# Adjacency block with hi/lo splits: the last pair of batches handled batch by batch

## The diff under test

Only the last pair and the convolutions of the pair before are affected; the loop is left as it is.

- TensorE: the four attention products of the pair before stand ahead of the grams, which they alternated with until now. The last pair's spreads of squares and norms, K turning and scaling go batch by batch. V chunks 0 to 2 stand ahead of the turns of batch 0, V chunk 3 ahead of those of batch 1. The convolutions of both pairs stand at the end, those of the pair before first.
- The mix of the two kernels is no longer made on VectorE: ScalarE scales both, and TensorE adds them in PSUM as it turns them (16 turns in place of 8).
- The last pair's convolution is accumulated onto the attention product in the same PSUM bank. GpSimd adds the bias to x apart, into the free x tile (`out_last`), and one VectorE addition of bank and tile makes the output.
- Two convolution results of the pair before are copied from PSUM by ScalarE and added by GpSimd. h, its split parts and the outputs of the last pair have tiles of their own.
- Stores of both pairs go out in another order.

The diff, cut to its core:

```diff
+        ATTEND_LAST = [(flat(gram[1][1]), ("y_lin", GP, LAST, 2)), (ring_bank("v_lo", 1), ("v_lo", C, LAST, 2)),
+                       (flat(rows), ("kl_sum", C, LAST, NC)), (flat(gram[0][0]), ("kT_lo", GP, LAST, 1))]
+        CONVOLVE_BEFORE = [(flat(gram[0][1]), ("kl_sum", C, LAST, C)), (ring_bank("v_lo", 2), ("v_lo", C, LAST, 3)),
+                           (ring_bank("v_lo", 3), ("v_lo", C, LAST, 4)), (flat(gram[1][0]), ("kT_lo", GP, LAST, 2))]
+
+        last_sq = [rows[:, 0, :], gram[0][1][:, 0, :]]
+        last_rn = [rows[:, 0, :], gram[0][1][:, 1, :]]
+
+        x_last, out_last = x_in[LAST % 2], x_in[1 - LAST % 2]
+        h_last, h1s_last = q_sb, [y[a][:, 0] for a in range(2)]
 
...
+                before = LAST - 1
+
+                def store_last(made, n, q, c, src):
+                    sp.wait_ge(S[made], n)
+                    sp.dma_start(out_pairs[q][:, c, :], src[:, c, :]).then_inc(S[f"st_out_{c}"], 16)
+
+                store(before, 0)
+                store(before, 1)
+                store_last("late_out", 1, before, 2, x1)
+                store_last("last_out", 1, LAST, 0, out_last)
+                store_last("late_out", 2, before, 3, x1)
+                for c in (1, 2, 3):
+                    store_last("last_out", c + 1, LAST, c, out_last)
...
+            def spread_squares_last(b):
+                if b == 0:
+                    after(pe, "kl_sum", C, LAST - 1, C)
+                else:
+                    after(pe, "kl_mask", GP, LAST, 1)
+                    after(pe, "y_lin", GP, LAST, 1)
+                after(pe, "dg_g", C, LAST, NC * (b + 1))
+                spread(sq, "mm_bcg", last_sq, (b,))
+
+            def spread_norms_last(b):
+                after(pe, "sqb", 1, LAST, b + 1)
+                after(pe, "rn_ready", 1, LAST, b + 1)
+                spread(rn, "mm_bcl", last_rn, (b,))
+
+            def turn_k_last(b):
+
+                after(pe, "kg_scaled", C, LAST, NC * (b + 1))
+                after(pe, "kl_scaled", C, 0, NC * (b + 1))
+                for m in range(NC):
+                    for k in range(NC):
+                        dst = k_turned[b][:, m, k * P:(k + 1) * P]
+                        pe.transpose(dst, kg[b][:, k, m * P:(m + 1) * P], ident[:])
+                        mm = pe.matmul(dst, kl[b][:, k, m * P:(m + 1) * P], ident[:], is_transpose=True, start=False, stop=True,
+                                       skip_group_check=True)
+                mm.then_inc(S["mm_kt"], 1)
+
...
+            def convolve_last(j, passes):
+
+                b, m = divmod(j, NC)
+                after(pe, "x1_ready", C, LAST, j + 1)
+                for a, made in ((0, "h1_hi"), (1, "h1_lo")):
+                    after(pe, made, C, LAST, NC * (b + 1))
+                    for w, of in passes:
+                        if of == a:
+                            for t in range(NC):
+                                mm = pe.matmul(ATTEND_LAST[j][0], adj2[w][:, t, m * P:(m + 1) * P], h1s_last[a][:, NC * b + t, :],
+                                               start=False, stop=True, skip_group_check=True)
+                mm.then_inc(S["mm_l"], 1)
 
...
             def last_pair(passes):
+                before = LAST
                 project_y(LAST, L)
                 project_y(LAST, G, (0, 1, 2))
                 turn_k(LAST - 1)
                 project_y(LAST, G, (3,))
-                attend(LAST, (0,))
+                attend(before)
                 gram_products(LAST, 0)
-                attend(LAST, (1,))
-                gram_products(LAST, 1)
+                gram_products(LAST, 1, (0,))
                 mirror(LAST, 0)
-                attend(LAST, (2,))
+                gram_products(LAST, 1, (1,))
+                spread_squares_last(0)
                 mirror(LAST, 1)
-                attend(LAST, (3,))
                 project_v(LAST, (0,), False)
-                spread_squares(LAST)
+                spread_norms_last(0)
+                spread_squares_last(1)
                 project_v(LAST, (1,), False)
-                spread_norms(LAST)
-                project_v(LAST, (2, 3), False)
-                turn_k(LAST)
-                convolve(LAST, 0, passes)
-                attend(PAIRS, (0, 1))
-                convolve(LAST, 1, passes)
-                attend(PAIRS, (2, 3))
-                convolve(LAST, 2, passes)
-                convolve(LAST, 3, passes)
+                spread_norms_last(1)
+                project_v(LAST, (2,), False)
+                turn_k_last(0)
+                project_v(LAST, (3,), False)
+                attend(PAIRS, (0,))
+                turn_k_last(1)
+                attend(PAIRS, (1, 2, 3))
                 for j in range(C):
-                    convolve(PAIRS, j, passes)
+                    convolve(before, j, passes)
+                for j in range(C):
+                    convolve_last(j, passes)
...
-            def normalise_h1(q, cs=range(C), half=0):
-                after(act, "norm1", 1, q, half + 1)
-                if is_last(q):
-                    after(act, "mm_l", C, q - 1, cs[-1] + 1)
+            def normalise_h1(q, cs=range(C)):
+                after(act, "norm1", 1, q, 1)
                 for c in cs:
+                    act.activation(h1s[0][:, c, :], x1[:, c, :], ACT.Relu, bias=nm1[:, c:c + 1],
+                                   scale=rs1[:, c:c + 1]).then_inc(S["h1_hi"], 1)
+
+            def normalise_h1_last(b):
+                after(act, "norm1", 1, LAST, b + 1)
+                for c in range(NC * b, NC * b + NC):
                     h1 = dict(bias=nm1[:, c:c + 1], scale=rs1[:, c:c + 1])
-                    act.activation(h1s[0][:, c, :], x1_of(q)[:, c, :], ACT.Relu, **h1).then_inc(S["h1_hi"], 1)
-                    if is_last(q) and half == 0:
-                        act.activation(h[:, c, :], x1_of(q)[:, c, :], ACT.Relu, **h1).then_inc(S["h1_f"], 1)
+                    act.activation(h1s_last[0][:, c, :], x_last[:, c, :], ACT.Relu, **h1).then_inc(S["h1_hi"], 1)
+                    if b == 0:
+                        act.activation(h_last[:, c, :], x_last[:, c, :], ACT.Relu, **h1).then_inc(S["h1_f"], 1)
...
+            def copy_sq_last(b):
+                after(act, "mm_bcg", 1, LAST, b + 1)
+                act.activation(sq_b[:, b, :], last_sq[b], ACT.Copy).then_inc(S["sqb"], 1)
+
+            def scale_l_last(b):
+                after(act, "col_l", 4, LAST, 4 * (b + 1))
+                for k in range(NC):
+                    c = NC * b + k
+                    act.activation(kl[b][:, k, :], kl[b][:, k, :], ACT.Copy, scale=fac_l[:, c:c + 1]).then_inc(S["kl_scaled"], 1)
+
+            def stage_before(c):
+
+                after(act, "mm_l", C, LAST - 1, c + 1)
+                act.activation(h[:, c, :], CONVOLVE_BEFORE[c][0], ACT.Copy).then_inc(S["out_staged"], 1)
...
             def last_pair():
+                v_hi = lambda j: split_hi(LAST, "mm_v", "v_lo", v[0], "v_hi", (j,))
                 kernel_and_y(LAST)
-                copy_q(LAST, range(C))
-                split_hi(LAST, "mm_v", "v_lo", v[0], "v_hi", (0,))
-                copy_sq_rows(LAST)
-                for b in range(GP):
-                    clamp_distance(LAST, b)
-                    gauss(LAST, b)
-                split_hi(LAST, "mm_v", "v_lo", v[0], "v_hi", (1,))
-                normalise_h1(LAST - 1, (0,))
+                copy_q(LAST, (0,))
+                normalise_h1(LAST - 1, (0, 1))
+                copy_q(LAST, (1,))
+                normalise_h1(LAST - 1, (2, 3))
+                copy_q(LAST, (2, 3))
+                copy_sq_last(0)
+                clamp_distance(LAST, 0)
+                gauss(LAST, 0)
+                v_hi(0)
+                copy_sq_last(1)
                 scale_g(LAST, 0)
-                split_hi(LAST, "mm_v", "v_lo", v[0], "v_hi", (2,))
+                clamp_distance(LAST, 1)
+                scale_l_last(0)
+                gauss(LAST, 1)
+                v_hi(1)
+                v_hi(2)
+                kernel_hi(LAST, (0,))
                 scale_g(LAST, 1)
-                normalise_h1(LAST - 1, (1,))
-                split_hi(LAST, "mm_v", "v_lo", v[0], "v_hi", (3,))
-                kernel_hi(LAST)
-                normalise_h1(LAST - 1, (2, 3))
-                for b in range(GP):
-                    normalise_h1(LAST, (NC * b, NC * b + 1), half=b)
+                scale_l_last(1)
+                v_hi(3)
+                kernel_hi(LAST, (1,))
+                normalise_h1_last(0)
+                stage_before(2)
+                stage_before(3)
+                normalise_h1_last(1)
...
+            def factor_l_last(b):
+                at, n = slice(NC * b, NC * b + NC), 4 * b
+                after(dve, "kl_sum", C, LAST, NC * (b + 1))
+                dve.tensor_tensor(deg_l[:, at], rn[:, at], sum_l[:, at], ALU.mult).then_inc(S["col_l"], 1)
+                after(dve, "col_l", 4, LAST, n + 1)
```

(163 more changed lines are left out.)

16 lines of the change are left out of this document (10 added, 6 removed).

## What the kernel has to compute

```python
h = max(layernorm(x), 0)
z_l, z_g, v = h @ W_lang.T, h @ W_grav.T, h @ W_V.T
zn  = z_l / max(norm(z_l), EPS)
A_l = max(zn @ zn.T, 0) * not_eye
d2  = max(sq + sq.T - 2 * z_g @ z_g.T, 0)          # sq: row sums of z_g * z_g
A_g = exp(-d2 / (2 * sigma * sigma)) * not_eye
K_l, K_g = row_stochastic(A_l * adj), row_stochastic(A_g * adj)
K = w_l * K_l + (1 - w_l) * K_g                     # w_l = sigmoid(gate_logit)
x = x + (K @ v) @ W_O.T
h = max(layernorm(x), 0)
x = x + einsum('bnf,nm->bmf', h, adj * adj) + bias
```

## The kernel as it stood

| | before |
|---|---|
| time, median of 3 (us) | 836.61 (835.68 to 837.6) |
| the profiled execution's own time (us) | 838.5 |
| its span (us) | 836.4 |
| PE busy | 817.1 us, 98% |
| DVE busy | 614.1 us, 73% |
| ACT busy | 391.4 us, 47% |
| POOL busy | 252.0 us, 30% |
| mean granted clock of TensorE | 0.988 |
| PE busy in the last two of 40 slices, tenths | 7, 4 |
| granted clock in the last two slices, tenths | 8, 6 |

### One profiled run, no edit

How to read it: one execution, slowest core, us unless ns; L and a number is a source line. 1 busy time by engine, 2 the same in 40 slices (tenths; PEclk the granted TensorE clock), 3 DMA queues, 4 the chain that set the end, 5 groups by cost and what they waited for, 6 DMA issues and landing times.

```text
span 836.4 us, 12617 instructions
## 1 busy us (share of the span) xinstructions
PE 817.1 (98%) x3972; PEld 676.1 (81%) x3972; DVE 614.1 (73%) x1684; ACT 391.4 (47%) x699; POOL 252.0 (30%) x290
## 2 busy tenths in 40 slices
PE   8999999999999999999999999999999999999974
PEld 8888888888888888888888888888888888888852
DVE  5836868687777858777785867878586777958466
ACT  4735463554445355444536445353644535364242
POOL 1001151523424151342316134331513333151124
PEclk9999999999999999999999999999999999999986
DMA  8101003020200202020020202002020201101002
GB/s 277 52 0 51 1 1 101 1 101 0 87 14 6 94 0 100 0 100 0 16 84 0 100 0 100 0 26 74 0 100 0 100 0 48 52 0 51 1 0 102
DMA packets 22323, 38.53 MB, mean 46 GB/s; under 512 B 2464, under 2 KB 4768, under 8 KB 22304
## 3 DMA queue, kind: packets, MB, share of 16 engines
q1 hardware_dynamic: 22304, 38.28, 13.3%
HBM read 21.50 MB, written 16.78 MB: 46 GB/s over the span
## 4 chain that ended last, share of the span: by engine, by line
PE 95%; DVE 3%; ACT 1%; issue 1%; POOL 0%; DVEq 0%; POOLq 0%
PE ring L253 38%; PE gram L253 21%; PE ring L329 9%; PE gram L329 5%; PE gram L331 4%; PE ring L331 4%; PE gram L357 3%; PE gram L309 2%; PE gram L386 2%; PE rows L364 2%; PE gram L285 1%; PE ring L309 1%; DVE st L711 1%; PE rows L482 0%; PE ring L274 0%
## 5 line engine op out<-in xcount | busy, mean ns | idle before, releaser
L562 ACT ACTIVATE q_sb<-gram 128x512 f32<-128x512 f32 x64 | 38.0, 594 | 161.3 <-PE gram L253 161.3
L253 PE MATMUL ring<-w_vo_hi,hT_hi 128*128 128x512 f32 x256 | 105.1, 411 | 0.0
L689 DVE TENSOR_TENSOR v_lo<-ring,v_hi 128x512 fp32r<-128x512 f32 x64 | 44.2, 690 | 76.7 <-ACT v_hi L523 76.7
L253 PE MATMUL ring<-w_vo_half,hT_lo 128*128 128x512 f32 x256 | 100.5, 393 | 0.0
L253 PE MATMUL ring<-w_vo_lo,hT_hi 128*128 128x512 f32 x256 | 100.4, 392 | 0.0
L253 PE MATMUL gram<-y_hi,hT_hi 128*128 128x512 f32 x256 | 99.7, 389 | 0.0
L253 PE MATMUL gram<-y_hi,hT_lo 128*128 128x512 f32 x256 | 99.6, 389 | 0.0
L253 PE MATMUL gram<-y_lo,hT_hi 128*128 128x512 f32 x256 | 99.6, 389 | 0.0
L523 ACT ACTIVATE y_hi<-ring 128x512 fp32r<-128x512 f32 x86 | 50.9, 593 | 72.9 <-PE ring L331 62.9
L815 DVE SCALAR_TENSOR_TENSOR h1s_lo<-h,h1s_hi 128x512 fp32r<-128x512 f32 x64 | 45.5, 715 | 49.4 <-POOL h L199 49.1
L1024 POOL TENSOR_SCALAR c_ve<-mv 128x4 f32<-128x4 f32 (+1 forms) x17 | 4.5, 265 | 251.4 <-DVE mv L722 251.4
(11 more groups left out here) (177 smaller groups left out, 1934.6 us busy)
## 6 DMA issues: line engine op xcount, KB each, us to landing
x_in<-in_x SPq DMA_DIRECT2D x64, 256.0 KB, 2.9
out<-x SPq DMA_DIRECT2D x60, 256.0 KB, 2.0
kernels<-in_w_lang_t SPq DMA_DIRECT2D x2, 512.0 KB, 3.9
x<-in_w_grav_t SPq DMA_DIRECT2D x2, 512.0 KB, 7.0
x_in<-in_w_v SPq DMA_DIRECT2D x1, 1024.0 KB, 9.7
q_sb<-in_w_o_t SPq DMA_DIRECT2D x1, 1024.0 KB, 11.7
out<-x_in SPq DMA_DIRECT2D x4, 256.0 KB, 3.2
adj_raw<-in_adj SPq DMA_DIRECT2D x1, 256.0 KB, 7.6
```

Source lines behind the costliest of these rows:

```text
L253: mm = pe.matmul(dst, lhs(a, t), rhs(b, t), start=(t == 0 and (a, b) == passes[0]), stop=(t == terms - 1 and (a, b) == passes[-1]))
L562: act.activation(q_sb[:, c, :], GRAMS[c], ACT.Copy).then_inc(S["q_copied"], 1)
L689: dve.tensor_tensor(dst, src, f(hi), ALU.subtract).then_inc(S[done], 1)
```

## On the chip

Run time went down by 1.4%.

| | before | after |
|---|---|---|
| time, median of 4 (us) | 837.11 (835.68 to 838.32) | 825.82 (825.17 to 825.87) |
| ratio of the times | | 0.9863, 95% interval 0.9849 to 0.9877 |
| span of the profiled execution (us) | 836.4 | 824.1 |
| end of the last matmul in it (us) | 832.39 | 816.40 |
| end of VectorE's last output addition (us) | 833.18 | 817.14 |

The kernel is 11.3 us faster by the medians and 12.3 us by the spans. VectorE's last output addition ends 16.0 us earlier (833.18 to 817.14), and GpSimd's last addition, which ended ahead of it before, ends at 817.35 us. 3.7 us of the 16.0 are given back behind that, since the end of the span comes 7.0 us after VectorE's last addition now, and came 3.2 us after it before.

The account below looks back on a forecast made before the run. After 800 us TensorE was taken to be short of operands, mainly waiting on VectorE. Idle -7.4, half clock about -3, turns +0.9, stores +0.5, closing chain -1.6 gave -10.6 us, to 826.0 us, range 821.0 to 831.0.

Parts of the forecast that it names:

- K without a wait: At the turns of the last pair's K: TensorE's 5.3 us wait falls under 1 us, attention products end some 7 us earlier.
- The closing waits: Closing convolutions: waits of 2.5 us for batch 1, 1.5 us for batch 0 stay; total idle 12.4 to about 5, -7.4.
- Half clock: Three late TensorE stretches at granted clock 0.50 lose 4.7 us; about 3 us of that come back.
- Eight more turns: Turning the last pair's K on TensorE: eight further turns cost +0.9 us.
- Bias additions and the last addition to x1 out of the closing chain: End of the kernel: these additions leave the closing chain, -1.6 us.
- Stores: End of the kernel: output stores arrive closer together, costing +0.5 us.
- The strongest rival: Last pair: finer ScalarE and VectorE order makes each batch wait, one more 5.3 us wait, about 843 us; slower given 0.04.

## Looking back

### Why the prediction was right in its sum, and where its terms were not

The measured 825.8 us stands beside a forecast of 826.0 us, and a gain of 11.3 us beside one of 10.6. The direction and the mechanism (operands ready earlier, TensorE waits less) were the forecast ones. That the sum came so close is luck: the forecast left 4.2 us too much idle time on TensorE and 3.2 us too little for the stores at the end, and these two misses nearly cancel. Two smaller ones cancel as well: 1.7 us more came back from the half clock, and a term of 1.6 us didn't show.

**Main cause.** TensorE no longer waits 5.3 us for the last pair's K, because VectorE and ScalarE finish one batch's K before the other's; and for the convolutions that close the kernel it waits 0.2 us instead of 7.1 us, in part because the four convolutions of the pair before now stand ahead of them and cover the last pair's norm. Its idle time at the end falls from 12.4 to 0.9 us, and its clock never drops to half while it works. With VectorE's distances, sums and factors of both batches put together again, and ScalarE's scaling of batch 0 behind its work on batch 1, the kernel took 833.2 us and TensorE waited 5.2 us for K. With GpSimd's bias additions also moved out of the way of that order it took 830.8 us and waited 3.4 us; this is the order alone, 5.0 us in the medians (3.2 us in the profiled executions). With the four convolutions put back in front of two attention products it took 828.6 us, with a wait of 3.8 us: 2.8 us for the cover. With the mix put back on VectorE, and the bias additions behind it, it took 826.6 us. So order and cover, taken out one at a time, are worth 7.8 of the 11.3 us, and the mix in PSUM next to nothing. The rest isn't isolated: all these runs keep the lighter chain of VectorE at the end (below) and the earlier place of the pair before's attention products, residuals and splits.

**The account.** From 780 us to the last matmul TensorE worked 39.85 of 52.40 us before and 35.45 of 36.40 us after: idle 12.55 and 0.95 us, -11.6 us. The three stretches at a clock of 0.50 held 9.38 us of work, half of it lost, and no such stretch is left: -4.7 us. Sixteen turns at full clock take 1.7 us, eight would take half of 1.97 us: +0.7 us. That is -15.6 of the 16.0 us by which the last matmul comes earlier (832.39 to 816.40 us); 0.3 us of the rest were there at 769 us already. Behind it come +3.7 us of stores, -12.3 us in the span.

**K without a wait: right.** The forecast was a wait under 1 us for K; there is none at either batch's turns. The last attention product ends at 807.98 instead of 816.27 us, 8.3 us earlier where 7 was forecast.

**The closing waits: the step that failed.** Ahead of the convolutions at the end the forecast kept 2.5 us of waiting for batch 1 and 1.5 us for batch 0, and so idle time of "12.4 to about 5". 0.2 us is left there. The four convolutions, 3.7 us of work, cover the norm of batch 0 whole: in the run without that cover the wait was 3.8 us. Batch 1 follows closely too. From the end of the last attention product to VectorE's last split of batch 1, 12.2 us passed before (816.27 to 828.48 us) and 6.7 us pass now (807.98 to 814.69 us). Two things that the two traces show make up most of that. The first the forecast had priced too low, in a term of its own (below): the old closing chain was stretched by GpSimd. In the trace of before, the shift of batch 0 (two numbers to a partition) took 1.22 us and that of batch 1 0.65 us, each with a bias addition beside it, two normalisations 1.81 us together and a split 1.37 us; without one the shift takes 0.14 us, a normalisation 0.55 us and a split 0.66 us. That is some 3 us of VectorE's time. The shift of batch 0 before, with the additions beside it, and after:

```profile
816.19 2.49 POOL L1040 TENSOR_TENSOR x<-x,bias_b 128x512 f32<-128x512 f32 x2
816.25 1.22 DVE L727 SCALAR_TENSOR_TENSOR c_nm<-mv,c_rs 128x2 f32<-128x2 f32 x1 [0.61 <-POOL c_rs L1026]
...
807.99 0.14 DVE L806 SCALAR_TENSOR_TENSOR c_nm<-mv,c_rs 128x2 f32<-128x2 f32 x1
```

The second is that VectorE has less to do there: two of four output additions of the pair before (0.68 us each) and one normalisation (0.55 us) went to ScalarE and GpSimd, 1.9 us in all. Besides, the last pair's convolutions now begin with the high parts, so batch 1's starts at 814.00 us, ahead of the end of its split. No run here puts any of this back alone, so the shares are read from the two traces, not isolated.

**Half clock: under-sized.** Of 4.7 us lost at half clock 3 were to come back; all did. No stretch at 0.50 is left while TensorE works, and its longest wait there is 0.5 us.

**Eight more turns: right**, +0.7 us against +0.9 us (the forecast took half of the 1.97 us that eight took at half clock, which is 1.0).

**Bias additions and the last addition to x1 out of the closing chain, -1.6 us: not found as a term of its own.** The account closes without it to 0.4 us. From the last matmul to VectorE's last addition 0.8 us passed before and 0.7 us pass now, so what leaves the chain can only show in the closing waits. Taken together with them the forecast was -9.0 us of idle time, and -11.6 us came.

**Stores: the other step that failed.** That the output stores arrive closer together was to cost +0.5 us; it cost +3.7 us. Before, the last addition was late and alone, and one chunk of 256 KB went out behind it. Now six chunks (1.57 MB) are given out from 816.15 us on, the last three from 817.98 us, when TensorE and VectorE have finished. One-microsecond windows of the changed kernel's end, the last columns being the DMA share and GB/s:

```profile
817.00:818.00 1.00, 0.00 (x0) 0.00 (x0) 0.14 (x1) 0.00 (x0) 0.36 (x1) 1.00 0.73 262
818.00:819.00 1.00, 0.00 (x0) 0.00 (x0) 0.00 (x0) 0.00 (x0) 0.00 (x0) 0.92 1.03 383
819.00:820.00 1.00, 0.00 (x0) 0.00 (x0) 0.00 (x0) 0.00 (x0) 0.00 (x0) 0.50 1.02 371
820.00:821.00 1.00, 0.00 (x0) 0.00 (x0) 0.00 (x0) 0.00 (x0) 0.00 (x0) 0.50 1.05 381
821.00:822.00 1.00, 0.00 (x0) 0.00 (x0) 0.00 (x0) 0.00 (x0) 0.00 (x0) 0.50 0.45 156
822.00:823.00 1.00, 0.00 (x0) 0.00 (x0) 0.00 (x0) 0.00 (x0) 0.00 (x0) 0.50 0.06 25
823.00:824.10 1.10, 0.00 (x0) 0.00 (x0) 0.00 (x0) 0.00 (x0) 0.00 (x0) 0.50 0.01 2
```

At some 380 GB/s 1.57 MB take 4.1 us, in which nearly all 16 DMA engines are busy. With one ready chunk stored ahead of the late ones, and the last late one behind all others, the kernel took 825.5 us, no difference that counts. From the end of this burst at about 821.5 us to the end of the span another 2.6 us pass; in the kernel before it was 1.6 us, from about 834.8 us. Until about 823.1 us the DMA share is near 0.06, as much as one of 16 engines, and then nothing moves for about the last microsecond, as before. What makes this tail longer than before stays open.

**The other side.** The strongest rival, that the finer order of ScalarE and VectorE makes each batch wait for its K and the time rises to about 843 us, wasn't what happened. That the order of these engines can make TensorE wait is real, but it is the coarse order that does: with both batches' sums together the wait was 5.2 us.

### What to carry to other kernels

A tail without a successor to interleave with was sped up here by the order in which the other engines serve TensorE: finish one batch's operands whole before the second's, and keep finished, independent matmul work back until those engines need the time. Look at which GpSimd operations run beside the VectorE operations that a matmul waits for; to make GpSimd wait cost nothing here, and it took 1.8 us off the chain that TensorE waited for. When the engines end earlier together, price the stores as one burst: bytes over the rate that the trace shows, not one store's time to landing.

### What the runs showed of the hardware

GpSimd's additions of two SBUF tiles hold up some VectorE operations until the addition ends. Beside them two mixing operations took 3.04 us instead of 0.88 us, a column operation of two numbers to a partition 1.28 us instead of 0.17 us, and one with two SBUF inputs 0.97 us instead of 0.22 us. A difference of a PSUM bank and an SBUF tile isn't held up: with the mix on VectorE and the bias additions behind it, it took 0.68 us beside one. Nor is a reciprocal of two numbers to a partition, 0.17 us in the midst of the additions. The Trainium skill (SBUF — State Buffer, "Who interferes with whom") says that a VectorE instruction with two SBUF inputs contends with a GpSimd instruction that reads SBUF, that `tensor_scalar` can enter a mode that does too, and that one with a single SBUF input outside such modes doesn't; these traces agree, with the numbers above. By that rule the changed kernel's place for the additions is a free one: at 795.25 us its VectorE begins with differences and cosine sums that read PSUM, and those keep their 0.69 and 0.42 us.

The granted clock fell to 0.50, the lower of its two levels, in some waits and not in others. With both batches' sums together TensorE waited from 797.17 to 802.41 us; the clock read 1.00 until 801 us, 0.87 in the next microsecond and 0.50 from 802 to 805 us. The eight turns of batch 0 then stood 0.21 us apart, against 0.11 us in the changed kernel, so the wait cost more than its length. With the four convolutions ahead of two attention products, the wait of 3.8 us ended at 815.31 us, and the clock read 0.72 in the microsecond from 815 us and 0.50 in the two that followed. With the sums together and the bias additions later, the wait was 3.4 us and the clock stayed at 1.00. In the kernel before, the clock also fell behind a wait of 2.8 us (0.88 from 823 to 824 us, 0.50 in the next), which came after 2.1 us of work that stood behind another wait, of 1.8 us. So the length of one wait alone doesn't tell whether it falls.
